# The residual laid into the PSUM tile by transposes ahead of the first feed-forward product, the second product 256 columns wide on top of it

## The chip, the cores and the metric

The kernel runs on one core of one Trainium2 chip. The metric is the device time of one execution in microseconds (us); the time of the kernel before is the median of three executions. Engines are named as in the profile: PE is TensorE's matrix product, PEld its weight load, DVE is VectorE, ACT is ScalarE, POOL is GpSimd, SP issues the transfers.

## What is computed

32 graphs ("blocks") of 256 nodes with 256 features go through four layers, each followed by a residual sum and a layer norm: a graph attention layer with four heads, an output attention and a feed-forward pair; a message layer; an eight-head attention; a second message layer. The change lies in the feed-forward pair of the first layer:

```python
out = jax.nn.elu(out)
ffn = jnp.maximum(out @ w1 + b1, 0.0) @ w2 + b2
y = ffn + out
mu = jnp.mean(y, axis=-1, keepdims=True)
var = jnp.var(y, axis=-1, keepdims=True)
return (y - mu) / jnp.sqrt(var + LN_EPS) * ln_gamma + ln_beta
```

## The kernel before

Each engine runs one long program written out by hand. An outer pass `i` runs from 0 to 35; in it `on(i, shift, step, ...)` issues a step for block `i - shift`, if that block exists. So each pass works on up to five blocks at once: the heads of block i, the output attention and feed-forward of block i-1, the first message layer and the queries and keys of block i-2, the attention of block i-3, the end of block i-4. Within a pass each engine's order is fixed by its own list of `on` lines. Engines wait for each other by semaphores, and an engine that waits issues nothing that stands behind the wait.

**PSUM.** The eight banks of 2 KB per partition are shared by many tiles in a fixed order (`BANKS`). Each bank has two semaphores: `full` counts tiles that PE has filled, `read` counts tiles whose last reader is done. `banks.vacant(tile, b)` is the count at which every earlier tile of that bank has been read. The bank of the change is

```python
    (("xt", 2), ("m0", 2), ("f", 0), ("e1", 0), ("k", 2), ("y", 1), ("s3", 2),),
```

so in each pass the tile `y` of block i-1 comes right behind the tile `k` (keys) of block i-2, and `s3`, one of the four score tiles that `scores(b, 0)` opens together, comes right behind `y`. A tile counts as read when its last reader, mostly the DVE step that subtracts a rounded upper part, has finished: `keys_lower` (L1073) for `k`, `feed_forward_sum` (L969) for `y`. Waits listed in `IMPLIED` are left out; "vacant y" isn't among them, "vacant hid" is.

**PE's order around the change.** `turn_x2` (transposes, L1216), `turn_2`, `project_o` (L1403), `turn_1 0`, `attend_2` and two projections `project_qk` for `k` and `q` (L1199), `turn_1 1` (L1216), `feed_forward_1` (L1309), `project_1 1 0` (L1199), `feed_forward_2` (L1321 and L1323), `turn_x3` (L1216), `project_1 1 1` (L1199), `scores 0` (L1376).

**DVE's order from the second layer's norm on.** `norm_2` (L958), logits, an inverse, `feats_lower`, `probs_t_lower_2`, `norm_4`, `x2t_lower`, an inverse, logits, `feats_lower`, `attention_sum` (L1030), `elu_2` (L937), `probs_t_lower_1 0` (L871), `stats_3` (L948), a negated maximum, `probs_t_lower_1 1` (L871), `keys_lower` (L1073), logits, `norm_3`, `queries_lower`, `feats_lower`, an inverse, a negated maximum, `feed_forward_sum` (L969).

**ACT's order there.** `keys`, a leaky step, `probs_t_1 1` (L589: copies the tile that `turn_1 1` filled), `hidden` (L641: reads the tile of `feed_forward_1` and writes `hid`), `variance 3`, two exponentials, `queries` and so on.

Operands of the feed-forward pair are plain float32; those of most other products are split into rounded upper and lower parts of type fp32r.

Of the kernel before, what the change touches and what calls it, by code (L numbers as in the profile page):

```python
# [114 lines left out]
def wait(eng, sem_value):  # L115
    sem, value, *bank = sem_value
    if value > 0 and not (bank and bank[0] in IMPLIED[eng.engine]):
        eng.wait_ge(sem, value)


def build(nc, x, xt, adj, adjt, w_heads, w_heads_t, w_out, w_out_t, a_columns, w1, w2, l1_wt, wq_t, wk_t, wv_t, wo_t,
# [6 lines left out]
    T = N // P  # L128
    K = D // P
# [4 lines left out]
    with ExitStack() as ctx:  # L134
        def sb(name, shape, dt=F32):
            return ctx.enter_context(nc.sbuf_tensor(name, shape, dt))
# [18 lines left out]
        w1_s, w2_s, wo_s = sb("w1_s", [P, K, D]), sb("w2_s", [P, K, D]), sb("wo_s", [P, K, D])  # L155
        ident = sb("ident_s", [P, P])
# [29 lines left out]
        hid = p2  # L186
        low2, nmax2 = sb("low2", [P, T]), sb("nmax2", [P, T])
        sum2, inv2 = sb("sum2", [P, T]), sb("inv2", [P, T])
        out2_t = sb("out2_t", [P, K, N])

        x1, x2 = sb("x1", [P, T, D]), sb("x2", [P, T, D])
        y = x1
# [29 lines left out]
        banks = Banks(ctx, nc, B)  # L222
# [948 lines left out]
        def _(pe):  # L1171
# [34 lines left out]
            def rows_cut(t):  # L1206
                return slice(t * P, (t + 1) * P)
# [94 lines left out]
            def feed_forward_1(b):  # L1302
                if b == 0:
                    pe.wait_ge(loaded_ff, 16 * N_FF)
                wait(pe, banks.was_read("av_", b))
                wait(pe, banks.vacant("hid", b))
                for m in range(K):
                    for k in range(K):
                        ins = nc.tensor.matmul(banks.half("hid")[:, m], w1_s[:, k, rows_cut(m)], out2_t[:, k],  # L1309
                                               start=(k == 0), stop=(k == K - 1))  # L1310
                ins.then_inc(banks.filled("hid", b)[0], 1)

            def feed_forward_2(b):

                wait(pe, banks.was_read("hid", b))
                wait(pe, banks.vacant("y", b))
                for t in range(T):
                    for c in range(K):
                        part = banks.half("y")[:, t, rows_cut(c)]
                        for k in range(K):  # L1320
                            nc.tensor.matmul(part, hid[:, k, rows_cut(t)], w2_s[:, k, rows_cut(c)],  # L1321
                                             start=(k == 0), stop=False)
                        ins = nc.tensor.matmul(part, out2_t[:, c, rows_cut(t)], ident[:], start=False, stop=True)  # L1323
                ins.then_inc(banks.filled("y", b)[0], 1)

            def own_and_messages(b, tile, t, rows_h, rows_l, turned, w_h, w_l):
# [107 lines left out]
            def iteration(i):  # L1434
# [35 lines left out]
                on(i, 2, project_qk, "q", 0)  # L1470
                on(i, 0, turn_1, 1)
                on(i, 1, feed_forward_1)
                on(i, 0, project_1, 1, 0)
                on(i, 1, feed_forward_2)
                on(i, 3, turn_x3)
                on(i, 0, project_1, 1, 1)
# [59 lines left out]
```

## Time and profile before

| | |
|---|---|
| median of three executions | 1723.23 us (1717.67 to 1723.38) |
| the profiled execution | 1715.24 us, span from first to last instruction 1713.3 us |
| PE busy | 1642.0 us, 96% |
| ACT, DVE, POOL busy | 80%, 78%, 59% |
| mean granted TensorE clock | 0.987 of full |
| share of the last chain on PE | 79% |

A row of a timeline is: start, duration, engine, line, operation, what it writes and reads, shapes, count, and in brackets the idle time before it with what ended it. Durations of matmuls overlap, as they are pipelined: 0.28 us of one narrow product hides behind the next one. What a group costs on PE is therefore read from start to start, or from the chain of work, whose pieces follow each other without overlap.

### The profile page before, as it was taken

What the parts mean: (1) busy time and instruction counts of PE and PEld (TensorE: products, weight loads), DVE (VectorE), ACT (ScalarE), POOL (GpSimd) and SP (SyncE); (2) the same over time, 40 slices, a digit from 0 to 9 for tenths busy, and PEclk for the clock granted to TensorE, in tenths of its full rate; (3) what the DMA queues carried; (4) which work ended last, traced back from release to release, by engine and by line L of the source; (5) the groups of instructions that cost most, each with busy time, mean ns of one, the idle gap of its engine ahead of it and who ended that gap; (6) DMA issues with size and microseconds to landing.
All of it is one profiled execution on the core that took longest, in us unless ns stands there. A gap on an engine that the chain in (4) does not pass through costs nothing.

```text
span 1713.3 us, 37727 instructions
## 1 busy us (share of the span) xinstructions
PE 1642.0 (96%) x13184; PEld 1443.3 (84%) x13184; DVE 1332.8 (78%) x4502; ACT 1373.1 (80%) x3755; POOL 1004.6 (59%) x937
## 2 busy tenths in 40 slices
PE   6789999999999999999999999999999999999985
PEld 5678898888889888889888888988888888888864
DVE  4467888877888887878888788888777888878774
ACT  4568888888888888888888888888888888888753
POOL 1356666555666555666655566665566665556643
PEclk9899999999999999999999999999999999999998
DMA  6000000000000000000000000000000000000000
GB/s 214 7 7 14 14 20 20 20 14 14 20 14 20 20 20 13 14 14 20 20 20 14 14 20 14 20 20 20 14 14 17 16 20 20 20 8 19 8 13 13
DMA packets 34348, 35.91 MB, mean 21 GB/s; under 512 B 2416, under 2 KB 33520, under 8 KB 34160
## 3 DMA queue, kind: packets, MB, share of 16 engines
q1 hardware_dynamic: 32416, 31.93, 6.1%
q8 instruction: 105, 1.72, 0.4%
q10 hardware_dynamic: 1744, 1.58, 0.3%
q14 instruction: 83, 0.68, 0.1%
HBM read 25.12 MB, written 8.39 MB: 20 GB/s over the span
## 4 chain that ended last, share of the span: by engine, by line
PE 79%; ACT 11%; DVE 5%; issue 3%; POOL 2%; DMA 1%; ACTq 0%; POOLq 0%; DVEq 0%
PE bank L1199 47%; PE bank L1216 12%; PE bank L1340 3%; PE bank L1321 3%; PE bank L1403 3%; PE bank L1376 3%; PE bank L1309 3%; DVE x L958 3%; ACT p L561 2%; ACT pt L602 2%; ACT g_key L543 2%; PE bank L1323 2%; ACT p L557 1%; ACT g_query L544 1%; ACT var_eps L509 1%
## 5 line engine op out<-in xcount | busy, mean ns | idle before, releaser
L375 POOL TENSOR_TENSOR p<-p,inv 128x512 f32<-128x512 f32 x416 | 444.2, 1068 | 358.1 <-DVE inv L923 356.0
L561 ACT ACTIVATE p<-p,nmax 128x256 f32<-128x256 f32 x832 | 414.0, 501 | 64.0 <-DVE nmax L889 56.0
L1216 PE MATMUL bank<-ident_s,p 128*128 128x128 f32 x1664 | 251.7, 278 | 8.9 <-POOL p L375 5.4
L1216 PEld LDWEIGHTS bank<-ident_s,p 128*128 128x128 f32 x1664 | 194.7, 142 | 41.5 <-POOL p L375 22.4
L889 DVE CUSTOM_DVE_ANT_0 p<-bank,att_mask 128x256 f32<-128x256 f32 x512 | 191.8, 416 | 21.5 <-PE bank L1216 14.7
L958 DVE TENSOR_SCALAR x<-x,mean_var,rstd 128x256 f32<-128x256 f32 x320 | 186.0, 623 | 28.8 <-POOL rstd L390 26.9
L390 POOL TENSOR_TENSOR rstd<-var_eps,minus_half 128x2 f32<-128x2 f32 x160 | 112.3, 702 | 153.5 <-ACT var_eps L509 153.5
L409 POOL TENSOR_TENSOR heads_l<-elu,heads_h 128x512 fp32r<-128x512 f32 x128 | 167.7, 1311 | 17.9 <-ACT heads_h L620 12.8
L889 DVE CUSTOM_DVE_ANT_0 p<-bank,gat_mask 128x256 f32<-128x256 f32 x320 | 122.4, 419 | 68.8 <-PE bank L1242 37.8
L1199 PE MATMUL bank<-pt_h,feats_h 128*128 128x256 f32 x512 | 153.1, 299 | 5.4 <-DVE pt_l L871 5.4
L561 ACT ACTIVATION_READ_ACCUMULATOR p<-p,nmax 128x1 f32 x832 | 158.2, 190 | 0.0
L1199 PE MATMUL bank<-wout_h,heads_h 128*128 128x258 f32 x512 | 148.1, 289 | 4.7 <-POOL heads_l L409 4.7
L602 ACT ACTIVATE pt<-bank 128x512 f32<-128x512 f32 x256 | 147.5, 577 | 4.5 <-PE bank L1216 4.5
L1199 PE MATMUL bank<-wout_l,heads_h 128*128 128x258 f32 x512 | 145.3, 284 | 0.0
L1199 PE MATMUL bank<-wout_h,heads_l 128*128 128x258 f32 x512 | 145.2, 284 | 0.0
L1199 PE MATMUL bank<-pt_h,feats_l 128*128 128x256 f32 x512 | 144.7, 283 | 0.0
L1199 PE MATMUL bank<-pt_l,feats_h 128*128 128x256 f32 x512 | 144.4, 282 | 0.0
L923 DVE RECIPROCAL inv<-sum 128x2 f32<-128x2 f32 x416 | 66.3, 159 | 75.2 <-ACT p L561 73.8
L948 DVE BATCH_NORM_STATS2 stats<-x 128x6 f32<-128x256 f32 x320 | 118.3, 410 | 2.7 <-POOL x L405 1.5
L1199 PE MATMUL bank<-wh_h,xt_h 128*128 128x512 f32 x256 | 118.3, 462 | 0.2 <-DVE wout_l L829 0.2
L1199 PEld LDWEIGHTS bank<-pt_h,feats_h 128*128 128x128 f32 x512 | 97.3, 190 | 12.0 <-DVE pt_l L871 6.4
L1199 PE MATMUL bank<-wh_h,xt_l 128*128 128x512 f32 x256 | 103.6, 405 | 0.0
(167 smaller groups left out, 5300.1 us busy)
## 6 DMA issues: line engine op xcount, KB each, us to landing
xt_l_given<-in_xt_dram SPq DMA_DIRECT2D x32, 256.0 KB, 2.7
x_s<-in_x_dram SPq DMA_DIRECT2D x32, 256.0 KB, 2.7
out_dram<-x SPq DMA_DIRECT2D x32, 256.0 KB, 2.2
wout_l_given<-in_w_out_dram SPq DMA_DIRECT2D x2, 512.0 KB, 8.7
l_l_given<-in_l_wt_dram SPq DMA_DIRECT2D x4, 256.0 KB, 8.2
rows<-in_row_vectors_dram SPq DMA_DIRECT2D x1, 640.0 KB, 9.1
wh_l_given<-in_w_heads_dram ACTq DMA_DIRECT2D x2, 256.0 KB, 4.6
wh_l_given<-in_w_heads_dram SPq DMA_DIRECT2D x2, 256.0 KB, 4.2
```

The source lines that it names most:

```text
L375: nc.gpsimd.tensor_tensor(probs, probs, spread(inv), ALU.mult).then_inc(done, 1)
L390: nc.gpsimd.tensor_tensor(rstd[:, i], var_eps[:, i], minus_half[:], ALU.pow).then_inc(rstd_ready[i], 1)
L409: nc.gpsimd.tensor_tensor(heads_l[:, 2 * h:2 * h + 2], elu1[:, h % 2], heads_h[:, 2 * h:2 * h + 2].bitcast(F32), ALU.subtract).then_inc(he ...
L561: last = nc.scalar.activation(probs[:, t], probs[:, t], ACT.Exp, bias=nmax[:, t:t + 1], scale=scale, accum_out=sums[:, t:t + 1])
L602: nc.scalar.activation(pt3[:, h % PT3], banks.half(f"t3_{h}"), ACT.Copy)\
L889: last = nc.vector.tensor_tensor_reduce(e[:, t], banks.half(tile)[:, t], mask[:, t], 1.0, 3e38, ALU.add, ALU.min, low[:, t:t + 1])
L923: nc.vector.reciprocal(inv, sums).then_inc(ready, 1)
L948: last = nc.vector.bn_stats(stats[:, i, t], src[:, t])
L958: last = nc.vector.tensor_scalar(buf[:, t], buf[:, t], mean_var[:, i, t, 0:1], rstd[:, i, t:t + 1], ALU.subtract, ALU.mult)
L1199: ins = nc.tensor.matmul(out_ap, a(k), c(k), start=(n == 0), stop=(n == 3 * tiles - 1))
L1216: ins = nc.tensor.transpose(banks.half(tile)[:, k, rows_cut(t)], src[:, t, rows_cut(k)], ident[:])
L1309: ins = nc.tensor.matmul(banks.half("hid")[:, m], w1_s[:, k, rows_cut(m)], out2_t[:, k], start=(k == 0), stop=(k == K - 1))
```

## The change

Four transposes of `out2_t` (the residual, held feature by node) go into `y` ahead of `feed_forward_1`, behind a wait for `y` to be vacant that formerly stood in `feed_forward_2`. The second product then adds to it, for each half of the nodes in two products of 256 columns. Before, it was written in four quarters of 128 columns, each of two products and one product of the residual with the identity.

```diff
@@ feed_forward_1
                 wait(pe, banks.was_read("av_", b))
+                wait(pe, banks.vacant("y", b))
+
+                for t in range(T):
+                    for c in range(K):
+                        nc.tensor.matmul(banks.half("y")[:, t, rows_cut(c)], out2_t[:, c, rows_cut(t)], ident[:],
+                                         start=t == c == 0, stop=False, is_transpose=True)
                 wait(pe, banks.vacant("hid", b))
@@ feed_forward_2
                 wait(pe, banks.was_read("hid", b))
-                wait(pe, banks.vacant("y", b))
-                for t in range(T):
-                    for c in range(K):
-                        part = banks.half("y")[:, t, rows_cut(c)]
-                        for k in range(K):
-                            nc.tensor.matmul(part, hid[:, k, rows_cut(t)], w2_s[:, k, rows_cut(c)],
-                                             start=(k == 0), stop=False)
-                        ins = nc.tensor.matmul(part, out2_t[:, c, rows_cut(t)], ident[:], start=False, stop=True)
+                for t in range(T):
+                    for k in range(K):
+                        ins = nc.tensor.matmul(banks.half("y")[:, t], hid[:, k, rows_cut(t)], w2_s[:, k],
+                                               start=False, stop=t == T - 1 and k == K - 1)
                 ins.then_inc(banks.filled("y", b)[0], 1)
```

## Rows read from the trace of the kernel before

**Rows 1.** The page: engine totals, and the granted clock in 40 slices.
```profile
PE 1642.0 (96%) x13184; PEld 1443.3 (84%) x13184; DVE 1332.8 (78%) x4502; ACT 1373.1 (80%) x3755; POOL 1004.6 (59%) x937
PEclk9899999999999999999999999999999999999998
```

**Rows 2.** The chain that ended last, 911 to 937 us: start, duration, what.
```profile
927.21 0.44 PE bank L1216 x4
927.64 1.73 PE bank L1309 x8
...
930.77 0.44 PE bank L1321 x4
931.21 0.22 PE bank L1323 x2
...
933.44 0.44 PE bank L1216 x4
```

**Rows 3.** The timeline around one feed-forward pair, 927 to 936 us.
```profile
927.48 1.89 PE L1309 MATMUL bank<-out_t,w_s 128*128 128x256 f32 x8
...
927.68 0.60 ACT L589 ACTIVATE pt_h<-bank 128x512 fp32r<-128x512 f32 x1 [0.29 <-PE bank L1216]
...
928.40 0.68 DVE L871 TENSOR_TENSOR pt_l<-bank,pt_h 128x512 fp32r<-128x512 f32 x1
...
929.00 0.87 DVE L1073 SCALAR_TENSOR_TENSOR k_l<-bank,columns,k_h 128x256 fp32r<-128x256 f32 x2
...
929.41 0.84 ACT L641 ACTIVATE p<-bank,columns 128x256 f32<-128x256 f32 x2 [1.13 <-PE bank L1309]
...
931.25 0.73 DVE L958 TENSOR_SCALAR x<-x,mean_var,rstd 128x256 f32<-128x256 f32 x2 [0.70 <-POOL rstd L390]
...
933.69 0.68 DVE L969 TENSOR_TENSOR x<-bank,rows 128x512 f32<-128x512 f32 x1
...
935.22 0.39 PE L1376 MATMUL bank<-k_h,q_h 32*128 32x256 f32 x4
```

**Rows 4.** The timeline, first and last of the 31 passes with both steps.
```profile
121.77 1.89 PE L1309 MATMUL bank<-out_t,w_s 128*128 128x256 f32 x8
...
123.21 0.87 DVE L1073 SCALAR_TENSOR_TENSOR k_l<-bank,columns,k_h 128x256 fp32r<-128x256 f32 x2
...
1633.12 1.89 PE L1309 MATMUL bank<-out_t,w_s 128*128 128x256 f32 x8
...
1633.35 0.84 DVE L1073 SCALAR_TENSOR_TENSOR k_l<-bank,columns,k_h 128x256 fp32r<-128x256 f32 x2
```

**Rows 5.** The timeline of PE where it restarts behind a DVE wait, 818 to 820 us.
```profile
818.86 0.66 PE L1216 MATMUL bank<-ident_s,x 128*128 128x128 f32 x4 [0.25 <-DVE x L958]
819.36 0.60 PE L1216 MATMUL bank<-ident_s,p 128*128 128x128 f32 x4
```

**Rows 6.** The timeline later in a pass, 848 to 850 us.
```profile
848.96 0.69 DVE L871 TENSOR_TENSOR xrt_l<-bank,xrt_h 128x512 fp32r<-128x512 f32 x1 [0.84 <-ACT xrt_h L669]
...
849.95 0.49 PE L1199 MATMUL bank<-l_h,xrt_h 128*128 128x512 f32 x1
```

**Rows 7.** Stretches: length, busy PE, PEld, DVE, ACT, POOL, granted clock, DMA.
```profile
850.00:900.00 50.00, 49.75 (x409) 43.95 (x408) 40.68 (x141) 42.06 (x117) 30.82 (x30) 1.00 0.06 18
1621.50:1624.50 3.00, 0.88 (x16) 0.31 (x8) 1.52 (x3) 1.68 (x6) 1.28 (x2) 1.00 0.00 0
1625.00:1628.00 3.00, 3.00 (x12) 2.62 (x11) 1.04 (x3) 1.08 (x2) 0.05 (x1) 0.50 0.00 0
1628.50:1631.50 3.00, 3.00 (x26) 2.95 (x25) 1.09 (x2) 0.97 (x2) 0.08 (x1) 1.00 0.26 87
1643.50:1646.50 3.00, 1.01 (x5) 0.51 (x4) 2.44 (x12) 1.37 (x6) 2.92 (x4) 1.00 0.02 5
1647.00:1650.00 3.00, 2.33 (x22) 2.10 (x20) 2.91 (x9) 2.64 (x10) 2.01 (x3) 1.00 0.00 0
1683.00:1689.00 6.00, 5.36 (x31) 3.65 (x32) 2.41 (x12) 4.37 (x15) 4.08 (x5) 0.50 0.00 0
```

## The prediction

> **What bounds the kernel now.** I read the page first: PE is busy for 96% of the span and at full clock in nearly every slice [rows 1]. Then a stretch in the middle: of 50 us PE is busy for 49.75, ACT for 42 and DVE for 41 [rows 7]. So a microsecond taken from PE there is worth a microsecond, and a microsecond in which PE stands still is lost, as only 0.25 us of idle PE per pass could take it up. Third, the chain, which shows what each step costs PE without the overlap of the pipeline: it goes through the first product (1.73 us, to 929.37), one projection (to 930.77), the second product, and on without a gap [rows 2]. Last, the timeline of the other engines around these steps [rows 3], since the change moves a wait. One pass takes (1633.12 - 121.77) / 30 = 50.4 us [rows 4].
>
> **The second product.** It begins at 930.77 and the next step at 933.44, so it costs 2.67 us: 24 pieces of 0.111 us, of which 16 are the float32 products of 128 columns (eight instructions that run as two passes each) and 8 are the residual, again two passes each [rows 2]. New: four products of 128 rows by 256 columns, which is just the shape and type of the first product, whose four products run as eight passes and take 1.73 us [rows 2]. Gain 0.94 us per block, 32 times: **-30.1 us**.
>
> **The transposes.** Four float32 transposes are one pass each, 0.44 us on the chain [rows 2]; behind a wait they take 0.50 us to the start of the next step (818.86 to 819.36) [rows 5]. They read what the first product reads, so nothing new is waited for by their operand, and they stand ahead of it on PE: all of it is paid. 31 times 0.50 and once 0.44: **+15.9 us**. The record of one transpose lasts some 0.27 us, but four records of 0.60 us together advance PE by 0.44, and the chain's figure is taken. The Trainium skill ("TensorE: Matmul & The Clock Gate", Part 4: PE-mode transpose) gives about 275 ns for one transpose in a kernel's context; the trace agrees as to the record. Taken as a price, that would be an estimated 4 x 0.275 = 1.10 us per block, and this term would be 35 us.
>
> **The moved wait.** This is the large term. `y` may be written only when `k` of the block behind has been read, and the reader that comes last is `keys_lower` on DVE. In the pass shown, PE starts the first product at 927.48, while `keys_lower` runs from 929.00 to 929.87 [rows 3]: 2.39 us later. Before, that was hidden: the wait stood behind the first product and a projection, 3.29 us on [rows 2], so PE never stood. Now it stands ahead of both. Over the 31 passes in which both steps exist, the distance from the first product's start to the end of `keys_lower` sums to 75.6 us: 2.31 us in the first, 1.07 in the last [rows 4], 2.31 to 2.92 in the 29 between, together 72.2. Block 0 has no keys behind it and doesn't wait.
>
> Does the distance shrink when PE comes later? The chain to `keys_lower` starts at PE itself: `turn_1 1` ends, ACT copies its tile (927.68), DVE subtracts (928.40 to 929.08), then does the keys (929.00) [rows 3]. DVE is busy without a gap from there to 929.87, and all of it lies behind PE's own steps in the same pass. None of it depends on the first product, so there is no deadlock and nothing starts sooner. From the release to PE's start I allow 0.04 us, an estimate with 0 and 0.1 as its ends. 75.6 + 31 x 0.04: **+76.8 us** (to 78.7).
>
> Who waits behind it? Behind the transposes on PE: the first product. ACT's `hidden` waits for that product (1.13 us of idle already) [rows 3], and behind `hidden` on ACT stand the variance of the third norm, two exponentials, the queries and a copy; behind these on DVE the third norm, the queries, and `feed_forward_sum`. So all engines shift by the stall together. DVE only gets one pair of logits done early, and then waits for the norm (idle 0.70 us already) [rows 3]. No DMA is issued by a moved instruction, and SP's and POOL's queues keep their order; POOL's next work hangs on ACT's variance and shifts too.
>
> **What is given back.** PE gets through the second product 0.94 us sooner after the first one than it does now, and meets its later partners sooner. `turn_x3` stands at 933.44 and its norm ends at 931.98: enough. The scores start at 935.22 and need `y` read, which ends at 934.37, set by ACT's queries and not by PE [rows 3]: room 0.85, so 0.1 us comes back. A message product later in the pass starts at 849.95, and its operand is ready at 849.65 [rows 6]: room 0.30, so up to 0.6 us comes back in each pass if that chain hangs on ACT. Bounds 0 and 31 x 0.6 = 19 us. I take 0.5 us where nothing else slows PE.
>
> **The clock.** The stall puts some 2.4 us without work (from the modelled end of the last product, about 2.3) into every pass, where now there is next to none. The trace shows such stretches only near its ends. After 1621.5 to 1624.5, with PE busy for 0.88 of 3 us, it ran at half clock (1.2 GHz) for the next 3 us and was back at 2.4 GHz behind them; 1643.5 to 1646.5, with 1.01 of 3 us, was followed by full clock; and one late dip covers all of 1683 to 1689 [rows 7]. A 3 us stretch around the new stall would hold less work than either of the first two. So a dip per stall is more likely than not; I take 7 in 10. The first dip lasted 3 to 4 us; one of 3.4 us costs half of that, 1.7 us, as what follows is dense PE work: 31 x 0.7 x 1.7 = **+37 us**, and where it dips nothing is given back, so that the term above is 31 x 0.3 x 0.5 = **+5 us**. Bounds: 0 (no dip), and 31 x 3 = 93 us if each dip lasted the 6 us of the late one. The Trainium skill (same page, "Loop structure matters more than you think") has it that matmuls behind a long wait run cold, and that speaks against this change. By that rule in full the clock term would be an estimated 31 x 1.7 = 53 us; the trace agrees in one stretch and not in the other.
>
> **The sum.** -30.1 + 15.9 + 76.8 + 4.7 + 36.9 = +104.2 us. The profiled execution took 1715.24 us, 1.9 of them around its span of 1713.3; it would take 1819. It was 8.0 us, or 0.5%, below the median of the runs, so against 1723.2 the forecast is **1827 us**, 6% slower. A change within 0.5% (8.6 us) is about what a measurement of this kernel can't tell from none.
>
> **Rivals.**
> The clock holds (0.27). For it: full clock in all inner slices [rows 1], and the stretch with 1.01 of 3 us busy that was followed by full clock [rows 7]. Against it: the new stall is emptier. Then the wait, transposes and second product are left, with all passes giving back 0.5 us: 76.8 + 15.9 - 30.1 + 15.5 = +78, so 1801 us; with nothing given back 1786.
>
> Every stall brings a long dip (0.06). For it: the late stretch of 6 us [rows 7]; against it, there PE had gaps after the first one as well (5.36 of 6 us busy), while here dense work follows. +62.6 + 53 to 93: 1839 to 1879 us.
>
> The moved wait doesn't bind, and the kernel gets faster (0.03). One mechanism: `keys_lower` ends before PE wants to write. It decides at 2.4 us sooner per pass. For it: DVE is only 78% busy over the span [rows 1]. Against: just there it has no gap, and the copy it waits for follows PE's own `turn_1 1` [rows 3]. Then -30.1 + 32 x 0.44 = -16.0 us, less up to 0.1 us a pass: 1707 to 1710 us.
>
> The stall is swallowed by idle that PE has anyway (0.02): within 0.5%. Against: 0.25 us in 50 [rows 7]. There would have to be 2 us per pass.
>
> The two remaining in 100 lie between these and the forecast, a partial stall with 1732 to 1780 us.
>
> **How the numbers follow.** The forecast (stall and dips in many passes) has 0.60 and by itself reaches from 1805 to 1850: dips in 3 to 10 of 10 stalls are 16 to 53 us on 1786 plus what is given back. The range of 8 in 10 takes in the rival in which the clock holds, almost to its bare bound, and the cheap end of the long dips: 1785 to 1855. Slower by over 0.5%: 0.60 + 0.27 + 0.06 + 0.02 = 0.95; faster 0.03; same 0.02.
>
> **What would show it.** In the profile after: PE with an idle of some 2.4 us ahead of the new transposes, put down to DVE L1073, 31 times, 70 us or more in total; the first product 2.9 us later after `turn_1 1`; ACT's `hidden` with 4 us of idle in place of 1.1; the second product as eight pieces in 1.73 us; a pass of 52.5 us at full clock, 53.7 on average with dips; the granted clock in the inner slices below full in some. PE's instruction count falls by 32 x (24 - 12) = 384. The prediction is wrong if there is no idle ahead of the transposes, if DVE's step moves with PE so that the idle is far from 2.4 us, if idle elsewhere in the pass has gone by the same amount, or, in size only, by how often and for how long the clock dips.

## The result and the profile after

The changed kernel took **1843.5 us** (median of four executions, 1843.1 to 1848.2) against 1721.3 of the kernel before (four executions): a ratio of **1.074, interval 1.071 to 1.077**, slower. The forecast was 1827 us, slower by 6%. The profiled execution took 1848.16 us with a span of 1846.4; that is 133 us more than the profiled one of before, of which 5 us were lost while the weights were still being loaded.

The page of the changed kernel, engine totals and granted clock, answers to [rows 1]:

```profile
PE 1679.5 (91%) x12800; PEld 1452.1 (79%) x12800; DVE 1344.3 (73%) x4502; ACT 1370.1 (74%) x3755; POOL 1002.2 (54%) x937
...
PEclk9799999999999999999999999999999999999998
```

There are 384 PE instructions fewer, as worked out, and yet PE is busy longer: products at half clock count as busy for longer. The waits of PE in the changed kernel (who waited for whom, us in total, times, longest):

```profile
PE bank L1310 <- DVE k_l L1073: 75.2, 31, 2.9
PE bank L1378 <- DVE x L969: 22.5, 31, 0.8
PE bank L1216 <- DVE x L958: 16.1, 34, 3.7
```

The first is the moved wait. The second is new too: PE waits ahead of the scores for `feed_forward_sum`. The timeline of a pass at full clock, to be laid beside [rows 3]:

```profile
999.79 0.60 PE L1216 MATMUL bank<-ident_s,p 128*128 128x128 f32 x4
...
1001.75 0.87 DVE L1073 SCALAR_TENSOR_TENSOR k_l<-bank,columns,k_h 128x256 fp32r<-128x256 f32 x2
...
1002.77 0.63 PE L1310 MATMUL bank<-ident_s,out_t 128*128 128x128 f32 x4 [2.37 <-DVE k_l L1073]
...
1003.23 1.89 PE L1315 MATMUL bank<-out_t,w_s 128*128 128x256 f32 x8
...
1005.16 0.84 ACT L641 ACTIVATE p<-bank,columns 128x256 f32<-128x256 f32 x2 [4.13 <-PE bank L1315]
...
1006.36 1.89 PE L1324 MATMUL bank<-w_s,p 128*128 128x256 f32 x8
...
1008.09 0.60 PE L1216 MATMUL bank<-ident_s,x 128*128 128x128 f32 x4
...
1008.77 1.29 POOL L427 TENSOR_TENSOR x<-x,l_db 128x512 f32<-128x512 f32 x1 [1.81 <-PE bank L1216]
...
1009.38 0.70 DVE L894 SCALAR_TENSOR_TENSOR nmax<-low 128x2 f32<-128x2 f32 x1
...
1010.00 0.68 DVE L969 TENSOR_TENSOR x<-bank,rows 128x512 f32<-128x512 f32 x1
...
1010.82 0.39 PE L1378 MATMUL bank<-k_h,q_h 32*128 32x256 f32 x4 [0.73 <-DVE x L969]
```

`turn_1 1` starts at 999.79 and the first product at 1003.23: 3.44 us, against 0.44 before (927.04 to 927.48). So 3.0 us are lost here: 2.54 by the wait and 0.46 by the transposes. The second product takes 1.73 us (1006.36 to 1008.09), 0.94 less, as forecast. But from the first product to the scores it is 7.59 us, against 7.74 before (927.48 to 935.22) [rows 3]: of the 0.94 us only 0.15 is left. Where it went is in the rows at 1008.77 and 1009.38. DVE's last negated maximum, an instruction on 128 by 2 numbers that took 0.14 us before, lasts 0.70 us here, and ends just as POOL's L427 does (1010.06). In the kernel before, the order was the other way round:

```profile
933.63 0.14 DVE L894 SCALAR_TENSOR_TENSOR nmax<-low 128x2 f32<-128x2 f32 x1
...
933.96 1.29 POOL L427 TENSOR_TENSOR x<-x,l_db 128x512 f32<-128x512 f32 x1 [2.75 <-PE bank L1216]
```

Another 0.24 us per pass is lost a little later. 0.16 of it stands ahead of a message product (at 1016.63), whose bank DVE's `feats_lower` (L857) has to read first; that step ends at 1016.48, and DVE works without a gap from the held maximum to there. In all, this pass takes 53.5 us from one `turn_1 1` to the next, 3.1 more than before. The other kind of pass takes 55.2 us: the clock falls to half (1.2 GHz) as the stall ends and stays there for 3.4 us. This was so behind 18 of the 30 stalls of over 2 us. Here are stretches of the changed kernel (length, busy PE, PEld, DVE, ACT, POOL, granted clock, DMA), first 4 us around the end of one stall (PE restarts at 892.49), then the 3 us behind another, then 800 us of the middle:

```profile
892.00:896.00 4.00, 3.51 (x11) 3.00 (x12) 1.03 (x5) 0.00 (x0) 0.00 (x0) 0.59 0.02 4
...
1003.00:1006.00 3.00, 3.00 (x17) 2.61 (x16) 0.30 (x2) 0.84 (x3) 0.00 (x0) 1.00 0.00 0
...
600.00:1400.00 800.00, 748.18 (x5809) 648.47 (x5808) 608.16 (x2048) 619.07 (x1710) 451.19 (x421) 0.98 0.05 16
```

### The profile page after: what moved, and what is told of

It reads as the page before. It is cut to its first block, busy times and chain, and to the rows that moved or that the text cites. A ratio compares the mean times of both kernels' runs of the same rounds, so it can differ in the third digit from the quotient of the medians.

```text
span 1846.4 us, 36958 instructions
## 1 busy us (share of the span) xinstructions
PE 1679.5 (91%) x12800; PEld 1452.1 (79%) x12800; DVE 1344.3 (73%) x4502; ACT 1370.1 (74%) x3755; POOL 1002.2 (54%) x937
## 4 chain that ended last, share of the span: by engine, by line
PE 55%; DVE 19%; ACT 15%; issue 5%; POOL 4%; DMA 2%; ACTq 0%; DVEq 0%; POOLq 0%
PE bank L1199 34%; PE bank L1216 7%; ACT p L561 5%; PE bank L1315 4%; DVE x L958 4%; PE bank L1378 3%; PE bank L1342 3%; DVE p L889 2%; POOL p L375 2%; DVE pt_l L871 2%; ACT pt L602 2%; ACT g_key L543 2%; DVE nmax L894 1%; DVE feats_l L857 1%; PE bank L1310 1%
## 5 line engine op out<-in xcount | busy, mean ns | idle before, releaser
L561 ACT ACTIVATE p<-p,nmax 128x256 f32<-128x256 f32 x832 | 414.5, 501 | 84.9 <-DVE nmax L889 53.4
L958 DVE TENSOR_SCALAR x<-x,mean_var,rstd 128x256 f32<-128x256 f32 x320 | 184.9, 621 | 148.7 <-POOL rstd L390 146.8
L641 ACT ACTIVATE p<-bank,columns 128x256 f32<-128x256 f32 x64 | 26.8, 471 | 161.6 <-PE bank L1315 161.6
```

The lines of the kernel that those rows point to most:

```text
L561: last = nc.scalar.activation(probs[:, t], probs[:, t], ACT.Exp, bias=nmax[:, t:t + 1], scale=scale, accum_out=sums[:, t:t + 1])
L958: last = nc.vector.tensor_scalar(buf[:, t], buf[:, t], mean_var[:, i, t, 0:1], rstd[:, i, t:t + 1], ALU.subtract, ALU.mult)
```

## The experiments

Three things had to be told apart: the price of the wait, the price of the clock behind it, and why the faster second product gave nothing back. All edits are against the kernel before or the changed kernel, as said. Ratios are against runs of the kernel before on the same chip.

**1. The wait alone.** The kernel before, with one wait moved and nothing else:

```diff
@@ feed_forward_1
                 wait(pe, banks.was_read("av_", b))
+                wait(pe, banks.vacant("y", b))
@@ feed_forward_2
-                wait(pe, banks.vacant("y", b))
```

> The kernel before, with nothing changed but the wait for a vacant y, which moves ahead of the first product. Theory: this wait is nearly all of the loss. PE stands 2.4 us ahead of the first product in 31 passes (75 us idle put down to DVE L1073), the clock dips in about 6 of 10 of them for 1.7 us each: 1721 + 77 + 31 = about 1829 us. Rival A: the stall alone doesn't make the clock dip (the transposes in it do): 1798 us. Rival B: the wait is only a part, and the transposes and what they disturb are the rest: under 1780 us.

Measured: 1850.0 us, ratio 1.077 (1.074 to 1.080), clock 0.958. One row of waits and one stretch:

```profile
PE bank L1310 <- DVE k_l L1073: 75.2, 31, 2.9
```

```profile
600.00:1400.00 800.00, 758.40 (x5942) 662.61 (x5941) 598.62 (x2035) 615.73 (x1697) 449.73 (x418) 0.96 0.05 16
```

The wait alone costs 132 us, more than the whole change with its 122, and rivals A and B fall. What the rest of the change adds (the transposes, what is given back) and what it saves (the second product, fewer dips) nearly cancel. The idle is the same 75.2 us. It comes out 20 us above the theory's number, because the clock dipped behind 29 of 30 stalls and not behind 18: each pass took 54.7 us. So the transposes are not needed for a dip, and how often it dips is no constant of the stall.

**2. The stall filled with work.** The changed kernel; the four instructions of the first product are issued once more ahead of the wait, and their result is overwritten by the same one:

```diff
                 wait(pe, banks.was_read("av_", b))
+                for m in range(K):
+                    for k in range(K):
+                        ins = nc.tensor.matmul(banks.half("hid")[:, m], w1_s[:, k, rows_cut(m)], out2_t[:, k],
+                                               start=(k == 0), stop=(k == K - 1))
                 wait(pe, banks.vacant("y", b))
```

> The changed kernel, with the first product issued once more ahead of the moved wait (eight passes, 1.73 us of PE work that is thrown away, inside a stall of 2.4 us). Theory: the idle shrinks to 0.7 us per pass, the pass stays as long as one at full clock (53.5 us), and the inner dips of the clock go: 1844 - 31 = about 1812 us. Rival A: the dips come from something else in the pass: 1844 us. Rival B: the added work isn't hidden, as DVE's keys come later with it: 1844 + 54 = 1898 us, less whatever the clock gives back.

Measured: 1817.5 us, ratio 1.057 (1.054 to 1.061), clock 0.986: 26 us faster than the changed kernel, with 256 more passes of PE. In the waits of this kernel the idle for the keys is down to 19.3 us; in the same 800 us the clock is full:

```profile
PE bank L1381 <- DVE x L969: 22.6, 31, 0.8
PE bank L1313 <- DVE k_l L1073: 19.3, 30, 1.0
```

```profile
600.00:1400.00 800.00, 775.75 (x6073) 673.77 (x6072) 619.76 (x2093) 632.37 (x1749) 465.23 (x433) 1.00 0.05 16
```

A pass takes 53.5 us here, that of the changed kernel at full clock. So the dips come with the emptiness of the stall, and useless work in it is free.

**3. The bare price of the wait.** The same filling in the kernel of experiment 1.

> The kernel before with the wait moved and the thrown-away first product ahead of it; narrow second product, no transposes. Theory: what is left is the bare price of the moved wait without a dip, 2.4 us and a restart in 31 passes: 1718 + 77 = about 1795 us, 55 us under the moved wait alone. Rival (the dips are not caused by the empty stretch): 1850 us.

Measured: 1800.2 us, ratio 1.049 (1.047 to 1.051); a pass of 53.0 us and no dip in the middle. The stall costs 2.6 us a pass, and the dips of experiment 1 cost 50 us: 29 times 1.7.

**4. Wait and transposes behind the first product and a projection.** The changed kernel, with the wait and the transposes moved to just ahead of the wide second product, behind the wait for the hidden values:

```diff
@@ feed_forward_1
-                wait(pe, banks.vacant("y", b))
-                (four transposes)
@@ feed_forward_2
                 wait(pe, banks.was_read("hid", b))
+                wait(pe, banks.vacant("y", b))
+                (four transposes)
```

> The changed kernel, with the wait and the four transposes put back behind the wait for the hidden values, just ahead of the wide second product; nothing stalls ahead of the first product. PE work per pass is 0.94 - 0.44 = 0.50 us less than in the kernel before. Theory (L894 is held by POOL's L427): turn_x3 and with it L427 start 0.5 us sooner, ahead of L894, which is then held for some 1 us; the sum ends about 0.2 to 0.6 us later than before, the scores wait for it, and the gain is lost: 1721 to 1729 us. Rival (no such hold; PE bound as before): 1721 - 16 = 1705 us.

Measured: 1731.1 us, ratio 1.007 (1.005 to 1.009). PE has half a microsecond less to do in each pass, nothing stalls ahead of the first product, the clock is full, and the kernel is slower than before, by more than the theory's upper end. Its timeline:

```profile
895.72 0.60 PE L1216 MATMUL bank<-ident_s,x 128*128 128x128 f32 x4
...
896.40 1.30 POOL L427 TENSOR_TENSOR x<-x,l_db 128x512 f32<-128x512 f32 x1 [2.24 <-PE bank L1216]
896.58 1.13 DVE L894 SCALAR_TENSOR_TENSOR nmax<-low 128x2 f32<-128x2 f32 x1
...
897.63 0.68 DVE L969 TENSOR_TENSOR x<-bank,rows 128x512 f32<-128x512 f32 x1
897.81 0.51 ACT L561 ACTIVATE p<-p,nmax 128x256 f32<-128x256 f32 x1 [0.85 <-DVE nmax L894]
...
898.46 0.39 PE L1377 MATMUL bank<-k_h,q_h 32*128 32x256 f32 x4 [0.76 <-DVE x L969]
```

L894 now starts 0.18 us behind POOL's L427 and lasts 1.13 us, again until POOL is done. The norm's transposes ended sooner, POOL started sooner, and it got in front of DVE. Both `feed_forward_sum` and ACT's exponential stand behind the maximum.

**5. The maximum behind the sum.** The changed kernel, DVE's order only:

```diff
-                on(i, 0, negated_max_1, 3)
                 on(i, 1, feed_forward_sum)
+                on(i, 0, negated_max_1, 3)
```

> The changed kernel, with DVE's last negated maximum of a pass (L894, 0.14 us) put behind feed_forward_sum in place of ahead of it. Theory: in the changed kernel L894 lasts 0.70 us because POOL's x3 constant (L427) now starts ahead of it and it is held until that ends; the sum is then late and PE waits 0.73 us for it ahead of the scores. With the swap that wait shrinks by about 0.55 us in each of 31 passes: 1844 - 17 = about 1826 us, and the longer L894 harms nobody. Rival: the sum is set by ACT's queries and PE came too early for it anyway: the wait stays near 0.6 us, 1840 to 1844 us.

Measured: 1845.2 us, ratio 1.074 (1.071 to 1.078): no change. The wait ahead of the scores did go, to about 0.1 us a pass, but another came: 29 times 0.35 us, ahead of the message product that stands behind DVE's `feats_lower`. ACT's last exponential still got its maximum late, and behind it came the variance on ACT and the root on POOL, for which the norm on DVE (L958) waits 0.33 us; all of DVE behind it is late:

```profile
PE bank L1199 <- DVE feats_l L857: 10.4, 29, 0.5
```

```profile
1012.72 1.45 DVE L958 TENSOR_SCALAR x<-x,mean_var,rstd 128x256 f32<-128x256 f32 x2 [0.33 <-POOL rstd L390]
```

A pass at full clock took 53.4 us, hardly less than before, and 22 of the 30 stalls were followed by a dip in place of 18. So the maximum has two customers. Putting it behind one of them moves most of the wait to the other; that the wait ahead of the scores came from the held maximum was right, that the late maximum harms nobody was not.

**6. The maximum early.** Experiment 4, with the maximum put where POOL is idle:

```diff
                 on(i, 3, norm_3)
+                on(i, 0, negated_max_1, 3)
                 on(i, 2, queries_lower)
 ...
-                on(i, 0, negated_max_1, 3)
                 on(i, 1, feed_forward_sum)
```

> The version with wait and transposes just ahead of the wide second product, and DVE's last negated maximum (L894) put ahead of queries_lower, where POOL is idle. Theory (in the version without this, POOL's L427 held L894 for 1.1 us, and both feed_forward_sum and ACT's last exponential hung on it): L894 takes 0.14 us again, PE's wait ahead of the scores goes, and PE's 0.50 us per pass is kept: a pass of 49.9 us, 1718 - 16 = about 1702 us. Rival: PE's earlier arrival is given back at the next partner whatever is done: 1715 to 1731 us.

Measured: **1701.3 us, ratio 0.990 (0.988 to 0.992)**, the fastest of all. Its timeline shows the same three instructions without a conflict, and PE is busy for 796 of 800 us:

```profile
875.42 0.15 DVE L894 SCALAR_TENSOR_TENSOR nmax<-low 128x2 f32<-128x2 f32 x1
...
876.97 1.30 POOL L427 TENSOR_TENSOR x<-x,l_db 128x512 f32<-128x512 f32 x1 [2.24 <-PE bank L1216]
...
877.15 0.67 DVE L969 TENSOR_TENSOR x<-bank,rows 128x512 f32<-128x512 f32 x1
...
878.20 0.39 PE L1377 MATMUL bank<-k_h,q_h 32*128 32x256 f32 x4
```

```profile
600.00:1400.00 800.00, 796.05 (x6383) 698.51 (x6382) 657.40 (x2245) 679.44 (x1877) 500.23 (x466) 1.00 0.06 17
```

A pass takes 49.9 us: the 0.50 us that the edit saves on PE is kept. The control, the same early maximum in the kernel before:

> The kernel before, with the same early place of L894 and nothing else. Theory: there POOL's L427 starts behind L894, nothing is held, and PE runs without a gap: no change, 1715 to 1720 us. Rival (the early maximum is a gain by itself, as ACT's exponential starts sooner): 1705 us or less.

Measured: 1719.1 us, ratio 1.000 (0.999 to 1.002). The early maximum is worth nothing where nothing held it. `feed_forward_sum`, which reads one operand from PSUM, runs beside POOL's L427 at its usual 0.67 us in the rows above; only the maximum, with two operands in SBUF, was held.

**7. The early maximum in the changed kernel.**

> The changed kernel with the early place of L894. Theory: the stall of 2.4 us and the dips stay, the wait of 0.73 us ahead of the scores and the 0.24 us behind it go: a pass at full clock of 52.6 us in place of 53.5, 1844 - 28 = about 1816 us. Rival (as with the maximum behind the sum): the waits move on, 1840 us or more.

Measured: 1841.4 us, ratio 1.071 (1.068 to 1.074). The number is the rival's, but its reason isn't: the wait ahead of the scores is at 0.1 us and none came in its place. What came was the clock: 27 of 30 stalls were followed by a dip in place of 18 (not 25, as the expectation below has it), and nearly every pass took 54.6 us; two in the middle without a dip took 52.9. To see the early maximum without the clock, the stall was filled as in experiment 2:

> The changed kernel with both: the thrown-away first product inside the stall and the early maximum. In the version with the early maximum alone, the pass at full clock came out near 52.8 us, but the clock dipped behind 25 of 30 stalls in place of 18. Theory: the early maximum does give 0.7 us per pass and the dips took it; without dips the pass is 52.8 us: 1718 + 31 x 2.4 = about 1792 us, some 23 us under the filled version without the early maximum. Rival: the maximum is worth nothing here: 1812 to 1818 us.

Measured: 1795.3 us, ratio 1.047 (1.044 to 1.049), a pass of 52.9 us. That is 22 us less than experiment 2, so with the stall filled, the held maximum cost 0.7 us in each of 31 passes.

**8. The cause of the stall moved.** The changed kernel, `keys_lower` ahead of three DVE steps:

```diff
+                on(i, 2, keys_lower)
                 on(i, 3, stats_3)
                 on(i, 0, negated_max_1, 2)
                 on(i, 0, probs_t_lower_1, 1)
-                on(i, 2, keys_lower)
```

> The changed kernel, with keys_lower put ahead of stats_3 and of the second transposed probabilities on DVE, so that the keys end some 1.6 us sooner against PE. Theory: PE's idle ahead of the transposes falls from 2.4 to about 0.8 us, and with it the dips go: 1844 - 48 - 31 = about 1765 us. Rival A: the stall shrinks but the dips stay: 1795 us. Rival B: the steps that come later for it (the norm's statistics, the second transposed probabilities) stop PE elsewhere: over 1800 us.

Measured: 1772.7 us, ratio 1.032 (1.029 to 1.034). The idle for the keys fell from 75.2 to 25.7 us, the dips of the middle went, and a pass takes 52.0 us:

```profile
PE bank L1310 <- DVE k_l L1073: 25.7, 31, 1.4
PE bank L1378 <- DVE x L969: 22.5, 31, 0.8
```

**9. The transposes right behind the first product.** Experiment 6, with wait and transposes there in place of ahead of the second product.

> As the best version so far (early maximum), but wait and transposes stand right behind the first product in place of ahead of the second. PE gets there 1.73 us later than in the changed kernel, so the wait for DVE's keys should be 2.4 - 1.7 + 0.1 = 0.6 to 0.7 us in most passes, with no dip: 1701 + 31 x 0.6 = about 1720 us. Rival (a wait this short is taken up by slack elsewhere): 1701 to 1706 us.

Measured: 1728.1 us, ratio 1.006 (1.004 to 1.008), with 19.2 us idle for the keys, 0.5 to 1.0 a time, a pass of 50.7 us. So a wait of 0.6 us is paid in full here (24 us over 31 passes, restart included), and the place of the same instructions is worth 27 us between this and experiment 6.

## Why the prediction was right, and where its sizes were off

**Direction and main term held.** The moved wait was read right: 31 times, put down to DVE L1073, 75.2 us of idle against 75.6 us of distance. The keys didn't move with PE, and ACT's `hidden` has 4.13 us of idle for 1.13. From the keys' end to PE's restart it is 0.15 us (1002.62 to 1002.77) and not the 0.04 allowed, nor within the 0.1 given as its end, so that the term is 80 us and not 77. The experiments with the wait alone confirm the price: 1800 us with the stall filled.

**The transposes and the second product held.** 0.46 us against 0.50, and 1.73 against 1.73. As a price for a transpose the chain's 0.11 us was right, and 275 ns would have been two and a half times too much, though each record lasts that long. The 0.50 us of PE work per block that the edit saves are real: experiment 6 keeps them, 17 us in all.

**The clock held as a mechanism, with a fair size.** It dipped behind 18 of 30 stalls, 1.7 us each: 31 us against 37. "7 in 10" was luck in part: with the same stall, 29 of 30 dipped in experiment 1, 27 in experiment 7 and 22 in experiment 5. That filling the stall stops the dips is shown. Why one stall is followed by a dip and an equal one isn't, is open: both the one that ended at 892.49 and the one at 1002.77 lasted 2.37 us. The rule of the Trainium skill that matmuls behind a long wait run cold ("TensorE: Matmul & The Clock Gate", "Loop structure matters more than you think") is borne out in most stalls of 2.4 us and in none of the 0.3 to 1.4 us of experiments 2 and 8.

**The step that failed is "what is given back".** It said 0.1 us at the scores and at most 0.6 us in all per pass, and 5 us in the sum with 19 as the upper end. It was 0.79 us at the scores and 0.24 behind them: 32 us. Two things were wrong in it. First, it took the sum on DVE to be set by ACT's queries alone and to stand still when PE comes sooner. PE's earlier transposes let POOL's L427 start sooner, and that held the maximum ahead of the sum. The 0.79 us are 0.94 less the room of 0.85, which was right, then 0.56 for the held maximum and 0.14 from the sum's end to PE's restart (1010.68 to 1010.82). The prediction had POOL's next work hang on ACT's variance and shift with it; L427 hangs on PE's transposes `turn_x3`. Second, it took nothing to be given back where the clock dips. But the partners count from the end of the first product, which the dip delays as well, and the wait ahead of the scores was 0.73 us in both kinds of pass.

With the measured terms the sum is 80 + 14 - 30 + 32 + 31 = 127 us, against 128 us between the two profiled executions without the loading, and 122 us between the medians. The forecast of 104 us lacked 27 us by the failed step and 3 by the restart; 6 us too much for the clock and 2 for the transposes hid a part of that. That it came so near was luck in this part.

## What to carry to other kernels

A wait that is hidden has a distance to its release; before moving it ahead of other work, read that distance in the timeline in every pass, and count it in full on the engine that is the bound. When a step on that engine gets faster, look at which other engine is thereby started sooner, and whether its instruction will now run beside one that it holds up: a change of one place in DVE's list turned a loss of 0.7% into a gain of 1.0%. And an empty stretch of 2.4 us can cost 1.7 us more in clock, which shows when it is filled with work that is thrown away.

## What the runs showed of the hardware

A DVE instruction with both operands in SBUF (128 by 2 numbers, 0.14 us) that began while a POOL instruction was running lasted until that one ended: 0.7 to 0.8 us in the changed kernel and 1.1 us in experiment 4, 29 times in each, and every time to within 0.02 us of POOL's end. A DVE sum of 128 by 512 with one operand in PSUM ran beside the same POOL instruction in 0.67 us, its usual time. The Trainium skill states this ("SBUF — State Buffer", Who interferes with whom): a DVE instruction with two SBUF inputs contends with a GpSimd instruction that reads SBUF, the port pair that they share is an exclusive lock, and the order of issue decides who blocks. The traces agree, with the numbers just given.

The clock went to 1.2 GHz, mostly for 3.4 us, at the end of 18 of 30 stalls of 2.3 to 2.9 us in one kernel, of 22, 27 and 29 of 30 in three others, and of none where the idle per pass was 0.3 to 1.4 us; a dip cost 1.7 us of the pass.
